# Gating of expert results split between VectorE and ScalarE in a three-layer mixture-of-experts graph network

### Which function is being tuned?

```python
h = x @ W_in + b_in                                  # 3125 nodes, H = 256
for l in range(3):
    agg = segment_sum(h[src], dst) / deg
    logits = concatenate([h, agg], axis=-1) @ router_W[l] + router_b[l]
    vals, idx = top_k(logits, 2)
    gate_dense = zeros_like(logits).at[rows, idx].set(softmax(vals))
    weak = relu(einsum('nh,ehf->nef', agg, weak_W[l]) + weak_b[l])
    sh = relu(einsum('nh,ehf->nef', agg, strong_W1[l]) + strong_b1[l])
    strong = einsum('nef,efh->neh', sh, strong_W2[l]) + strong_b2[l]
    moe = einsum('ne,neh->nh', gate_dense, concatenate([weak, strong], axis=1))
    h = h + sigmoid(h @ conf_W[l] + conf_b[l]) * moe
return x0 + h @ W_out + b_out
```

### Which lines change?

The scaling of the first half of each unit moves to VectorE, behind a drain, between the bias addition of the second half and the lower part that follows it. ScalarE keeps the scaling of the second half. The semaphore that both scalings counted becomes two, one for each half; the scatter of a half waits for its own, and a load of rows waits for both. At the end of a phase each engine fills up its own semaphore for the units that pad the last four.

```diff
--- before.py
+++ after.py
@@ -1096,9 +1096,8 @@
             lo_ready = sem("lo_ready")
             y_done = sem("y_done")
             y_ready = sem("y_ready2")
-            y_final = sem("y_final")
+            y_final = [sem("y_final0"), sem("y_final1")]
             y_free = sem("y_free")
-            pad_ready = sem("pad_ready")
             y_out = [sem(f"y_out{q}") for q in range(YRING)]
 
             x_bank = (0, 7)
@@ -1238,7 +1237,8 @@
 
                     def rows(i, p, first):
                         U = 2 * i + p
-                        hold(sp, y_final, 2 * (units + 3 * l + U) + 2)
+                        for s in range(2):
+                            hold(sp, y_final[s], units + 3 * l + U + 1)
                         hold(sp, x_in[p], 16 * (loads_before + i) + 1)
                         sp.dma_start(x_rows[:, bass.ds(U % RING, 1)].rearrange("p o s f -> p (o s) f"),
                                      slot_x[bass.ds(first, TOK), :].rearrange("(s p) f -> p s f", p=P)
@@ -1339,7 +1339,7 @@
                             U = YRING * i + q
                             landed((q + 2) % YRING, quads_before + i + q // 2)
                             for s in range(2):
-                                hold(pool, y_final, 2 * (units + 3 * l + U) + s + 9)
+                                hold(pool, y_final[s], units + 3 * l + U + 5)
                                 nc.gpsimd.indirect_dma_start(
                                     out=results[:], out_offset=bass.IndirectOffsetOnAxis(ap=dest[:, q, s:s + 1], axis=0),
                                     in_=y_sb[:, q, s], in_offset=None, bounds_check=LAYERS * 2 * N - 1, oob_is_err=False
@@ -1353,7 +1353,7 @@
                 slow = act.value_load(slow_flag[0:1, 0:1], min_val=0, max_val=1)
                 act.sem_inc(aT_ready, 2)
                 act.sem_inc(hi_ready, KF)
-                act.sem_inc(y_final, 8)
+                act.sem_inc(y_final[1], 4)
                 for u in range(2):
                     act.sem_inc(at_used[u], 1)
 
@@ -1440,12 +1440,12 @@
                         nc.scalar.activation(x_now[:], x_rows[:, bass.ds(U % RING, 1), :, 0:H].rearrange("p o s f -> p (o s) f"),
                                              ACT.Copy).then_inc(x_staged, 1)
 
-                    def gate(e, G, U, s):
-
+                    def gate(e, G, U):
+                        s = 1
                         hold(act, y_ready, 2 * G + s + 3)
                         y = y_sb[:, bass.ds(U % YRING, 1), s].rearrange("p o f -> p (o f)")
                         scale = x_rows[:, bass.ds(U % RING, 1), s, H + 1:H + 2].rearrange("p o f -> p (o f)")
-                        nc.scalar.activation(y, y, ACT.Relu if e < NWEAK else ACT.Copy, scale=scale).then_inc(y_final, 1)
+                        nc.scalar.activation(y, y, ACT.Relu if e < NWEAK else ACT.Copy, scale=scale).then_inc(y_final[s], 1)
 
                     def unit(e, G, S, U):
                         X = G + l
@@ -1455,8 +1455,7 @@
                                 upper(X + 1, s)
                                 if s == 0:
                                     stage_rows(X + 2, U + 2)
-                            for s in range(2):
-                                gate(e, G, U, s)
+                            gate(e, G, U)
                             return
                         for f in range(KF):
                             hold(act, unit_done, KF * S + f + 1)
@@ -1469,12 +1468,10 @@
                         for s in range(2):
                             upper(X + 1, s)
                         stage_rows(X + 2, U + 2)
-                        for s in range(2):
-                            gate(e, G, U, s)
+                        gate(e, G, U)
 
                     def pad(U):
-                        hold(act, pad_ready, l + 1)
-                        act.sem_inc(y_final, 6)
+                        act.drain().then_inc(y_final[1], 3)
 
                     before = before_layer(act)
                     hold(act, small_in, 48 * (l + 1))
@@ -1510,6 +1507,7 @@
                 dve.sem_inc(lg_taken, 1)
                 dve.sem_inc(lo_ready, 2)
                 dve.sem_inc(y_ready, 2)
+                dve.sem_inc(y_final[0], 4)
                 nc.vector.memset(nowhere[:], LAYERS * 2 * N)
                 dve.wait_ge(zeroed, 1)
 
@@ -1658,6 +1656,16 @@
 
                         hold(dve, y_free, YRING * before[3] + l + U + 1)
 
+                    def gate(e, U):
+
+                        y = y_sb[:, bass.ds(U % YRING, 1), 0].rearrange("p o f -> p (o f)")
+                        scale = x_rows[:, bass.ds(U % RING, 1), 0, H + 1:H + 2].rearrange("p o f -> p (o f)")
+                        dve.drain()
+                        if e < NWEAK:
+                            nc.vector.tensor_scalar(y, y, 0.0, scale, ALU.max, ALU.mult).then_inc(y_final[0], 1)
+                        else:
+                            nc.vector.tensor_scalar(y, y, scale, None, ALU.mult).then_inc(y_final[0], 1)
+
                     def dest_of(U):
                         return dest[:, bass.ds(U % YRING, 1)].rearrange("p o s -> p (o s)")
 
@@ -1673,17 +1681,20 @@
                                                         ).then_inc(lo_ready, 1)
                             for s in range(2):
                                 lower(X + 1, s)
-                        for s in range(2):
-                            result(e, G, U, s)
-                            if e < NWEAK:
-                                lower(X + 1, s)
+                        result(e, G, U, 0)
+                        if e < NWEAK:
+                            lower(X + 1, 0)
+                        result(e, G, U, 1)
+                        gate(e, U)
+                        if e < NWEAK:
+                            lower(X + 1, 1)
 
                     def pad(U):
 
                         for k in range(YRING - 1):
                             ring_free(U + k)
                             nc.vector.tensor_copy(dest_of(U + k), nowhere[:])
-                        dve.drain().then_inc(pad_ready, 1)
+                        dve.drain().then_inc(y_final[0], 3)
 
                     before = before_layer(dve)
                     counts = counts_of(dve, l)
```

### Where does the old version spend its time?

How to read it: one execution, slowest core, us unless ns; L and a number is a source line. 1 busy time by engine, 2 the same in 40 slices (tenths; PEclk the granted TensorE clock), 3 DMA queues, 4 the chain that set the end, 5 groups by cost and what they waited for, 6 DMA issues and landing times. The chain is left out here.

```text
span 1616.0 us, 43438 instructions
## 1 busy us (share of the span) xinstructions
PE 1273.5 (79%) x7809; PEld 993.3 (61%) x7809; DVE 961.2 (59%) x3966; ACT 942.8 (58%) x2137; POOL 581.6 (36%) x685
## 2 busy tenths in 40 slices
PE   2889899984999858984599994696579997679636
PEld 2644444443777647983477773596467775579524
DVE  8799899970666545553356665553436666455334
ACT  1577777772666447772466653675346664577501
POOL 7365556101222244334212333533312223442322
PEclk9899999996999989995599997998569999899855
DMA  2036776765566343226456643532745552442265
GB/s 70 7 104 167 190 194 161 199 187 186 178 200 200 109 120 103 85 65 138 93 183 203 205 149 96 163 85 73 151 126 184 203 206 102 131 125 77 59 135 108
DMA packets 142379, 222.96 MB, mean 138 GB/s; under 512 B 32391, under 2 KB 110239, under 8 KB 142280
## 3 DMA queue, kind: packets, MB, share of 16 engines
q1 hardware_dynamic: 110872, 167.02, 35.3%
q0 software_dynamic: 31408, 54.84, 12.1%
HBM read 130.48 MB, written 96.12 MB: 140 GB/s over the span
## 5 line engine op out<-in xcount | busy, mean ns | idle before, releaser
L1759 PE MATMUL bank<-h_parts,shared 128*128 128x512 f32 x1875 | 484.7, 407 | 29.3 <-ACT shared L1370 29.3
L1759 PEld LDWEIGHTS bank<-h_parts,shared 128*128 128x128 f32 x1875 | 341.3, 191 | 92.5 <-issue 29.5
L1343 POOL DMA_INDIRECT token_results<-at_in_sb,dest x192 | 187.6, 977 | 285.4 <-ACT at_in_sb L1448 251.5
L1316 POOL DMA_INDIRECT slot_inputs<-phase_buffer,slot_now x150 | 147.2, 981 | 382.0 <-DVEq L1592 259.6
L1370 ACT ACTIVATE shared<-at_in_sb 128x640 fp32r<-128x640 f16 x375 | 242.6, 725 | 5.4 <-POOLq L947 3.1
L606 DVE TENSOR_SCALAR oh_m<-iota_m,key_m 128x400 f16<-128x400 f16 x980 | 234.8, 317 | 1.6 <-issue 1.2
L704 PE MATMUL bank<-oh_m,oh_s 128*128 128x400 f16 x980 | 197.1, 332 | 22.8 <-DVE oh_m L606 10.1
L140 PE MATMUL bank<-identf,h_new 128*128 128x128 f32 x200 | 62.2, 411 | 121.7 <-DVE h_new L990 112.3
L704 PEld LDWEIGHTS bank<-oh_m,oh_s 128*128 128x128 f16 x980 | 84.6, 96 | 114.4 <-issue 67.1
L492 ACT ACTIVATE oh_s<-bank 128x512 f16<-128x512 f32 x250 | 144.0, 599 | 0.8 <-PE bank L718 0.3
L479 ACT ACTIVATE piece<-bank 128x400 f16<-128x400 f32 x196 | 99.2, 506 | 64.8 <-PE bank L704 48.5
(11 more groups left out here) (198 smaller groups left out, 2467.6 us busy)
## 6 DMA issues: line engine op xcount, KB each, us to landing
at_in_sb<-at_scratch SPq DMA_DIRECT2D x75, 800.0 KB, 5.0
slot_inputs<-fill SPq DMA_DIRECT2D x24, 1161.0 KB, 9.1
phase_buffer<-slot_inputs SPq DMA_DIRECT2D x96, 258.0 KB, 2.9
at_scratch<-piece SPq DMA_DIRECT2D x25, 800.0 KB, 3.9
stage<-in_pieces SPq DMA_DIRECT2D x60, 256.0 KB
phase_buffer<-token_results SPq DMA_DIRECT2D x48, 128.0 KB, 2.4
phase_buffer<-token_results POOLq DMA_DIRECT2D x48, 128.0 KB, 3.6
token_results<-at_in_sb,dest POOLq DMA_INDIRECT x192
```

What stands on the lines that cost most here:

```text
L1316: nc.gpsimd.indirect_dma_start(out=slot_x[:], out_offset=bass.IndirectOffsetOnAxis(ap=slot_now[:, v % 2, k:k + 1], axis=0), in_=agg_out[:, ...
L1343: nc.gpsimd.indirect_dma_start(out=results[:], out_offset=bass.IndirectOffsetOnAxis(ap=dest[:, q, s:s + 1], axis=0), in_=y_sb[:, q, s], in ...
L1759: last = nc.tensor.matmul(bank[u][:, 0:2 * H], at_r[:, slot, s, :], h_parts[:, s].rearrange("p k f -> p (k f)"), start=(a + s == 0), stop= ...
```

### How long did it take before?

| what | value |
|---|---|
| median of 3 runs | 1625.0 us (1617.39 to 1631.31) |
| profiled execution, its time and span | 1617.62 us, 1616.0 us |
| TensorE matmul busy | 1273.5 us, 79% |
| VectorE busy | 961.2 us, 59% |
| ScalarE busy | 942.8 us, 58% |
| GpSimd busy | 581.6 us, 36% |
| scalings on ScalarE (L1448) | x174, 82.7 us, idle before them 39.8 us |
| scatters of GpSimd (L1343) | x192, 187.6 us, idle before them 285.4 us, 251.5 us of it for the scalings |
| transposes of phase B (L1786) | x360, 67.3 us, idle before them 85.6 us, 84.3 us of it for the staging copy |

### Faster or slower?

New time over old: 1.0085, so slower.

The changed kernel is slower: 1635.7 us (median of 15 runs, 1630.9 to 1641.0) where the kernel before took 1624.1 us (15 runs, 1616.5 to 1631.3). The ratio is 1.0085, with a 95% interval of 1.0071 to 1.0099 (the quotient of the two medians alone is 1.0071). The profiled execution has a span of 1632.3 us against 1616.0 us.

A forecast was written before the change was run, and what follows sets the result against it. Weak units were taken as bound by a loop through TensorE and ScalarE's upper halves, strong ones by nearly full TensorE and late scalings; 1625 + 1 - 6 - 1 = 1619 us, between 1604 and 1634.

The forecast's parts named there:

- the strong units' saving: Expert stage, 38 strong units: ScalarE's lone scaling would end 0.16 us earlier, filling part of TensorE's hole; 6 us saved.
- the scatters: Scatters would start some tenths earlier, which matters only at the end of a layer; about 1 us saved in all.
- VectorE's cost: New scaling on VectorE: 484 ns from the nearest row, from PSUM, with about 0.08 us of drain; estimated 0.56 us.
- The weak units' sum: About 49 weak units: VectorE's added work barely fits, register work could spill 0 to 0.1 us; 0 to +5 us, likeliest +1.
- the unit that the forecast read: Weak unit in the earlier trace: VectorE waits 0.62 us for ScalarE before its second lower half, where the scaling goes.
- room for 0.56 us: Weak units: the new scaling with its drain would fit, barely, into VectorE's 0.62 us wait for ScalarE.
- The forecast's way to the other side: If scaling, drain and address registers cost VectorE about 0.9 us, strong units gain nothing: 15 us more, 1640 us.
- a weak loop of 3.5 us: VectorE's own turn setting the time of weak units, which recur every 3.19 us: 49 x 0.3 us more.

### Why was the prediction wrong?

The forecast was 1619 us, between 1604 and 1634 us, a small gain; the kernel took 1635.7 us and lost 0.85%. The step that failed is the strong units' saving: the forecast let ScalarE's lone scaling start 0.1 us after the second half's result, and it starts 0.36 us after it.

The main cause is that ScalarE was left the wrong half. In a strong unit VectorE starts the first half's result 0.70 us ahead of the second's. Before, ScalarE scaled the first half in that time, and only the second scaling counted. The change took away the scaling that cost nothing and kept the one that must wait for the last result. Strong turns, from one unit's first result to the next one's, went from 6.50 to 6.68 us (6.50 to 6.67 us in a second pair of traces), 6.3 and 6.0 us over 35 turns. With the halves changed over, ScalarE scaling the first and VectorE the second, each with the same work, strong turns fell to 6.27 us and the time to 0.9989 of the kernel before.

The strong turns are the largest single part of the loss, and not all of it. Of the 16.3 us between the first two traces they are 6.3 us, TensorE's clock 4.8 us, the weak turns 0.7 us and the rest of the program 4.5 us; in the second pair, 12.6 us apart, they are 6.0, 0.3, 1.1 and 5.1 us. The forecast had nothing for the clock and nothing for the rest of the program beyond the scatters.

**The strong units, forecast at 6 us saved, cost 6 us.** The 0.36 us was to be read in the trace of before: the first result ended at 649.37 us and its scaling started at 649.73 us. The second scaling started only 0.24 us after its own result, and that was not because it queued: ScalarE was done with the first 0.15 us after the second result's end. The traces also record ScalarE's sequencer, which waits for the semaphore and works out the addresses in the two rings. Means over all 38 strong units, counted from the end of the result that is scaled:

| | before, 1st scaling | before, 2nd scaling | after, the lone one |
|---|---|---|---|
| the wait is over | 0.05 us | 0.05 us | 0.05 us |
| register instructions behind it | 2, 0.15 us | 1, 0.07 us | 2, 0.17 us |
| the scaling starts | 0.35 us | 0.24 us | 0.36 us |
| the scaling ends | 0.86 us | 0.75 us | 0.87 us |

So the second scaling had one register instruction fewer to wait for. What the two shared, as it seems from the counts, was done ahead of the first, before the second result was there. The lone scaling has both behind its wait, and so ends 0.12 us later after the second result than the second one did. Whether it could be done ahead of the wait was not tried.

The waits of ScalarE's scalings for VectorE from 630 to 700 us, before, after, and with the halves changed over (columns: total us, times, longest us):

```profile
ACT at_in_sb L1448 <- DVE at_in_sb L1654: 10.6, 11, 1.2
```

```profile
ACT at_in_sb L1448 <- DVE at_in_sb L1652: 19.0, 11, 2.1
```

```profile
ACT at_in_sb L1449 <- DVE at_in_sb L1654: 12.9, 11, 1.3
```

Eleven scalings that waited for 10.6 us in all, and had a second one right behind each, became eleven that wait for 19.0 us. The Trainium skill (Perfetto Trace Analysis, on a DVE or Act instruction) says that a profiled interval begins when the ALUs execute and that the semaphore's way to the other engine lies behind its end, outside both rows. The trace agrees: 0.36 us lie between the two rows, and neither contains them. Only 0.05 us of it pass until ScalarE's wait is over; the other 0.31 us are the register work and the start of the scaling.

**Of the 0.18 us a turn about 0.1 us is this.** With VectorE's scaling left out the turn was 6.61 us, with the split in strong units alone 6.59 us, 0.11 and 0.09 us above the kernel before, and in both the scaling started 0.36 us after the result. The remaining 0.07 to 0.09 us came only where VectorE scaled both kinds of unit. There the two results stood 0.81 to 1.11 us apart in 7 of 38 units, where in the kernel before they never stood more than 0.71 us apart. VectorE's instructions between them are the same in number and kind, so where the code lies may matter; that was not tried, and the cause stays open.

**The scatters, forecast some tenths earlier, came later.** VectorE scales the first half only after the second result, so the first scatter after a layer's last result went from 1.31, 1.03 and 1.02 us to 1.69, 1.41 and 1.43 us, 1.2 us in all, and a layer's last scatter ended 0.3 us later, 1.0 us in all. With the halves changed over the first scatter was back at 1.31, 1.03 and 1.02 us.

**VectorE's cost was about right in strong units and too low in weak ones.** 0.56 us was estimated in either for the scaling and the drain ahead of it, which holds VectorE back until its own result before is finished. They take 0.19 + 0.35 = 0.54 us in a strong unit, inside time in which VectorE would have waited for ScalarE. The 0.35 us is less than the 0.48 us of the nearest row, which reads PSUM; the Trainium skill (VectorE: DVE Perf Modes, on the TRN2 errata) also has a smaller fixed cost for an operation from SBUF to SBUF than for one from PSUM, and the trace agrees in direction. In weak units the two take 0.24 + 0.50 = 0.74 us.

**The weak units' sum was as forecast, their cost on VectorE was not.** About 1 us more was forecast, 0.7 and 1.1 us were measured in the two pairs. In the unit that the forecast read, VectorE had waited 0.62 us for ScalarE where the new scaling went; its 0.74 us filled that and 0.12 us more. That the turns grew by no more than about 1 us in all is in part luck, as the forecast had counted on room for 0.56 us. The forecast's way to the other side, 1640 us through a weak loop of 3.5 us, did not come about: weak turns are 3.3 us in all traces.

**The clock of TensorE was missing from the sum.** At a layer's change from weak to strong units TensorE is idle for 2.2 to 2.3 us in either kernel. Sometimes the granted clock then falls from 1.0 to 0.5 (2.4 to 1.2 GHz), and the unit takes 10.2 us instead of 8.6 us. In the first pair of traces that put 4.8 us on the changed kernel, in the second 0.3 us. The kernel before had it in 1 of 6 such places, the changed kernel in 4 of 6. Over all eight traces (the two kernels twice and four variants once) it came in 9 of 12 places where VectorE scaled weak units and in 3 of 12 where it did not. That leans towards the change, but the places are too few to call it the cause. The Trainium skill (TensorE: Matmul & The Clock Gate, on what is actually happening) says that the point at which the clock changes differs from run to run of one kernel. The traces agree: in the changed kernel's first layer the clock fell 1.16 us after the first strong product in one trace and 0.90 us in the other, and in its other two layers it fell in one trace and not in the other.

**Some 5 us lie outside these turns, and most of them are unexplained.** There the changed kernel is 4.5 us longer in the first pair and 5.1 us in the second, 1.0 us of it the late scatters; two traces of one kernel differ there by 1.5 and 2.1 us. It is no matter of one kind of unit: against the first trace of before, with VectorE scaling in weak units alone it is 4.4 us, in strong units alone 4.6 us, with the halves changed over 2.8 us. In the stage that adds up the results, whose source was not touched, VectorE's idle time before its two main additions went from 81.4 to 84.7 us, and from 80.4 to 83.7 us in the second pair. The part of it that is VectorE's own issue went from 31.1 to 36.2 us and from 31.2 to 36.1 us. That fits code that lies in another place, and is argued, not shown.

### What carries over to other kernels?

When work is to be taken from an engine, ask which of its pieces stands behind the last thing it waits for. A piece that runs while the next operand is still being made is free, and moving it elsewhere gains nothing; it can even cost, if the piece had also carried address work for those behind it. The one to try is the last: moved, it made a strong turn 0.23 us shorter here, though the whole kernel was not shown to be faster than before (0.9989, 0.9968 to 1.0011). And take the time from a producer's end to its consumer's start from a row that has the same wait and the same register work behind it, here 0.36 us.

### What did the runs show of the hardware that was not expected?

After the same idle time of 2.2 to 2.3 us TensorE's granted clock halved for 3.4 us in some layers and not in others, and from one execution of the same kernel to the next (3 of 3 places, then 1 of 3, in the changed kernel). Each time cost about 1.6 us, 0.1% of this kernel, so a difference of that size between two single traces needs a second pair.

A ScalarE instruction that waits for VectorE's result saw its wait end 0.05 us after that result's end and started 0.24 us after it with one register instruction between, and 0.35 to 0.36 us with two.

VectorE's scaling of 128x256 numbers took 354 ns in strong units (352 to 356) and 499 ns on average in weak ones (352 to 609; 452 ns in the second trace of the same kernel). The weak form has a maximum more and runs beside ScalarE's copies; which of the two makes it longer was not separated.
